# A decoder's mixture of experts: the store of an expert's answers behind the next loads, the transposes one block later

## The chip, the cores and the metric

The kernel runs on one core of one Trainium2 chip as a single launch. Times are device microseconds of that core. TensorE multiplies, VectorE (DVE), ScalarE (ACT) and GpSimd (POOL) work on tiles in the core's memory, and SyncE (SP) issues most of the transfers from and to the chip's main memory. Each engine runs its own list of instructions in order and waits on semaphores for the others. Of three timed runs of the kernel before, the median is 3141.9 us (3138.22 to 3142.24).

## The reference, cut to what matters

The reference is a decoder of two layers over 32 sequences of 256 rows with 256 features. Each layer has a self attention, a cross attention and a feed-forward part. The change lies in the feed-forward part of the first layer, a mixture of 16 experts: a router gives each of the 8192 rows to one expert, an expert takes its first 512 rows, and the others get zero.

```python
cap = -(-n_tok // n_exp)                       # 512
score = jax.nn.softmax(xf @ Wg + bg, axis=-1)
gate = jnp.max(score, axis=-1)
idx = jnp.argmax(score, axis=-1)
...
buf = jnp.zeros((n_exp, cap, d), x.dtype).at[idx, safe_pos].add(jnp.where(keep[:, None], xf, 0.0))
h = jax.nn.relu(jnp.einsum('ecd,edh->ech', buf, W1) + b1[:, None, :])    # 256 -> 1024
y = jnp.einsum('ech,ehd->ecd', h, W2) + b2[:, None, :]                   # 1024 -> 256
out = y[idx, safe_pos] * gate[:, None]
```

## The kernel before

The kernel goes through phases: the first layer's attentions and the router (A), the experts (C), and then the second layer's self attention (D) and the rest (E). In the router each row of an expert has been written to a place in `queue` in main memory. Phase C reads from there, and writes the answers to `expert_out`; phase D gathers them.

Phase C (`phase_c`) computes 16 experts one after the other. An expert has 512 rows and 1024 hidden features, in 8 blocks of 128 hidden features, so there are 128 blocks, numbered n through all experts; n % 8 is a block's place in its expert. The factors are split into a high and a low part, and a product is three products of the parts. For every block TensorE does the up product (`pe_c_up`, six matmuls of 512 columns, L2041) and, for the block three before (`LAG`), the down product (`pe_c_down`, twelve matmuls of 256 columns, L2078 and L2081), which adds into four banks over the expert's eight blocks. So an expert's answers are complete in the third block of the next expert.

Around these, in each block: ACT makes the high part of a pair of weight blocks (L2006 for the up weights on even blocks, L2020 for the down weights on odd ones) and reads the up product's bank twice (`act_c_high` L2050, `act_c_hidden` L2057); POOL makes the low part of the weights (L2012, L2026); DVE makes the low part of the hidden block (`dve_c_low`, L2064). Once per expert DVE adds the bias to the four banks of answers (`dve_c_out`, L2091) into the tile `ex_y`, of which there is one. Beside this DVE runs 160 steps that quantise the weights of a later layer (`dve_weights`, `fp_` tiles, L1743 to L1768), spread over blocks 8 to 119.

The rows of an expert come in row by row (`ex_x`, one tile, L1947), and TensorE turns them: eight transposes into banks 2 and 3 (`pe_c_turn`, L1967), in the block with n % 8 == 3 of the expert before. ACT copies the high part from there (`act_c_x_high`, L1976), DVE subtracts the low part (`dve_c_x_low`, L1983), both one block later. In the fifth expert TensorE, ACT and DVE also make the products of the next phase's positions (`pe_positions`, L2239 and L369), in the same two banks.

The order of the work is written out by hand: `pe_phase_c`, `act_phase_c`, `dve_phase_c` and `pool_phase_c` run over the blocks, and `sp_phase_c` over the experts. SyncE's list for expert e is: the rows of e+1 (after the transposes of e, which read the only tile of rows), the first weights and their bias of e+1 (L1908, L1909, into the tile of e-1, after e-1's last split and last hidden block), the second weights and their bias (L1915, L1916, after e-1's last split and answers), and then the store of the answers of e (`sp_c_out`, L2099), which waits until DVE has them ready. ACT's first split of an expert's weights waits for all four of its loads (`loaded`). DVE does not overwrite the tile of answers until the store before has landed (semaphore `y_out`).

Of the kernel before, what the change touches and what calls it, by code (L numbers as in the profile page):

```python
# [25 lines left out]
E = 16  # L26
# [1821 lines left out]
def pe_weights(c, n):  # L1848

    f, s, bank = c.ff, c.ff.ws, 6 + n % 2  # L1850
    c.pe.wait_ge(s.quant, 10 * (FC, 2 * FC, SLICES)[min(n // 4, 2)])
    c.pe.wait_ge(*c.bank_out[bank])
    if n < 8:
        raw, k, at = f.raw[n // 4], n // 2 % 2, (range(0, 4), range(4, FC))[n % 2]
        for i, rc in enumerate(at):
            m = c.nc.tensor.transpose(c.banks[bank][:, i * P:(i + 1) * P], raw[:, rc, k * P:(k + 1) * P], c.consts.ident[:, :])
    else:
        k = 2 * (n - 8)
        m = turn(c, bank, f.raw[2][:, :, k * P:FI], WIDTHS[k:k + 2])
    m.then_inc(s.turned, 1)  # L1860
    c.bank_out[bank] = (s.copied, n + 1)
# [26 lines left out]
QC, MC = CAP // P, FH // P  # L1888
# [73 lines left out]
def pe_c_turn(c, e, k):  # L1962
    s, r, bank = c.ex.s, c.ex, 2 + k
    c.pe.wait_ge(s.x_in, 16 * (e + 1))
    c.pe.wait_ge(*c.bank_out[bank])
    for q in range(QC):
        m = c.nc.tensor.transpose(c.banks[bank][:, q * P:(q + 1) * P], r.x[:, q, k * P:(k + 1) * P], c.consts.ident[:, :])  # L1967
    m.then_inc(s.turned, 1)
    c.bank_out[bank] = (s.x_low, 2 * e + k + 1)


def act_c_x_high(c, e, k):
    s = c.ex.s
    c.act.wait_ge(s.turned, 2 * e + k + 1)
    c.act.wait_ge(s.up, MC * (e - 1))
    c.nc.scalar.activation(c.ex.x_high[e % 2][:, k, :], c.banks[2 + k][:, :], ACT.Copy).then_inc(s.x_high, 1)  # L1976
# [25 lines left out]
def act_c_up_high(c, j):  # L2002
    s, r, (par, count) = c.ex.s, c.ex, loaded(j)
    c.act.wait_ge(s.w_in[par], count)
    c.act.wait_ge(s.up, 2 * (j - 1))
    c.nc.scalar.activation(r.w1_high[j % 2][:, :, :], up_piece(r, j), ACT.Copy).then_inc(s.w1_high, 1)  # L2006
# [9 lines left out]
def act_c_down_high(c, j):  # L2016
    s, r, (par, count) = c.ex.s, c.ex, loaded(j)
    c.act.wait_ge(s.w_in[par], count)
    c.act.wait_ge(s.down, 2 * (j - 1))
    c.nc.scalar.activation(r.w2_high[j % 2][:, :, :], down_piece(r, j), ACT.Copy).then_inc(s.w2_high, 1)  # L2020
# [9 lines left out]
def pe_c_up(c, n):  # L2030

    s, r, bank = c.ex.s, c.ex, n % 2
    e, m1 = divmod(n, MC)
    c.pe.wait_ge(s.x_low, 2 * e + 2)
    c.pe.wait_ge(s.w1_low, n // 2 + 1)
    c.pe.wait_ge(*c.bank_out[bank])
    w, x = (r.w1_high[n // 2 % 2], r.w1_low[n // 2 % 2]), (r.x_high[e % 2], r.x_low[e % 2])
    cols = slice(m1 % 2 * P, (m1 % 2 + 1) * P)
    for i, (a, b) in enumerate(((0, 0), (0, 1), (1, 0))):
        for k in range(KC):  # L2040
            m = c.nc.tensor.matmul(c.banks[bank][:, :], w[a][:, k, cols], x[b][:, k, :], start=(i + k == 0), stop=(i + k == 3))  # L2041
    m.then_inc(s.up, 1)
    c.bank_out[bank] = (s.hid, n + 1)


def act_c_high(c, n):
    s, r, (e, m1) = c.ex.s, c.ex, divmod(n, MC)
    c.act.wait_ge(s.up, n + 1)
    c.act.wait_ge(s.down, n - LAG)
    c.nc.scalar.activation(r.high[n % (LAG + 1)][:, :], c.banks[n % 2][:, :], ACT.Relu,  # L2050
                           bias=r.b1[e % 2][:, m1:m1 + 1]).then_inc(s.high, 1)


def act_c_hidden(c, n):
    s, r, (e, m1) = c.ex.s, c.ex, divmod(n, MC)
    c.act.wait_ge(s.low, n - 1)
    c.nc.scalar.activation(r.hid[n % 2][:, :], c.banks[n % 2][:, :], ACT.Relu,  # L2057
                           bias=r.b1[e % 2][:, m1:m1 + 1]).then_inc(s.hid, 1)
# [8 lines left out]
def pe_c_down(c, n):  # L2067

    s, r, at = c.ex.s, c.ex, n % (LAG + 1)
    e, m1 = divmod(n, MC)  # L2070
    w = r.w2_high[n // 2 % 2][:, m1 % 2, :], r.w2_low[n // 2 % 2][:, m1 % 2, :]
    c.pe.wait_ge(s.high, n + 1)
    c.pe.wait_ge(s.w2_low, n // 2 + 1)
    for q in range(QC):
        if m1 == 0:
            c.pe.wait_ge(*c.bank_out[4 + q])
        for b in range(2):
            c.nc.tensor.matmul(c.banks[4 + q][:, 0:D], r.high[at][:, q * P:(q + 1) * P], w[b], start=(m1 + b == 0), stop=False)  # L2078
    c.pe.wait_ge(s.low, n + 1)
    for q in range(QC):  # L2080
        m = c.nc.tensor.matmul(c.banks[4 + q][:, 0:D], r.low[at][:, q * P:(q + 1) * P], w[0], start=False, stop=(m1 == MC - 1))  # L2081
    m.then_inc(s.down, 1)
    for q in range(QC):
        c.bank_out[4 + q] = (s.y, QC * e + q + 1)
# [9 lines left out]
def sp_c_out(c, answer, e):  # L2094

    s, y = c.ex.s, c.ex.y
    if e < E - 1:
        c.sp.wait_ge(s.y, QC * (e + 1))
        c.nc.sync.dma_start(answer, y[:, :, :]).then_inc(s.y_out, 16)  # L2099
    else:  # L2100
        c.sp.wait_ge(s.y, QC * e + 2)
        c.nc.sync.dma_start(answer[:, 0:2, :], y[:, 0:2, :]).then_inc(s.y_out, 16)
        c.sp.wait_ge(s.y, QC * (e + 1))
        c.nc.sync.dma_start(answer[:, 2:4, :], y[:, 2:4, :]).then_inc(s.y_last, 16)


def pe_phase_c(c):
    for k in range(KC):
        pe_c_turn(c, 0, k)
    for n in range(BLOCKS + LAG):  # L2110
        if n < BLOCKS:
            pe_c_up(c, n)
        if n % MC == 3 and n // MC + 1 < E:
            for k in range(KC):
                pe_c_turn(c, n // MC + 1, k)
        if n == 4 * MC + 5:
            pe_positions(c)
        if n >= LAG:
            pe_c_down(c, n - LAG)
    for n in range(TURNS):  # L2120
        pe_weights(c, n)


def act_phase_c(c):
    for k in range(KC):
        act_c_x_high(c, 0, k)
    act_c_up_high(c, 0)
    for n in range(BLOCKS):
        if n % 2 == 0 and n // 2 + 1 < PIECES:
            act_c_up_high(c, n // 2 + 1)  # L2130
        if n % 2 == 1:
            act_c_down_high(c, n // 2)
        act_c_high(c, n)
        act_c_hidden(c, n)
        if n % MC == 4 and n // MC + 1 < E:
            for k in range(KC):
                act_c_x_high(c, n // MC + 1, k)
        if n == 4 * MC + 6:
            act_positions(c)
    for n in range(TURNS):  # L2140
        act_weights(c, n)


def dve_phase_c(c):
    for k in range(KC):
        dve_c_x_low(c, 0, k)
    steps = 10 * SLICES
    for n in range(BLOCKS + LAG):
        if n < BLOCKS:
            dve_c_low(c, n)  # L2150
        if n % MC == 4 and n // MC + 1 < E:
            for k in range(KC):
                dve_c_x_low(c, n // MC + 1, k)
        if n >= MC + LAG - 1 and (n - LAG + 1) % MC == 0:
            for q in range(QC):
                dve_c_out(c, (n - LAG + 1) // MC - 1, q)
        for step in range(steps * (n - MC) // (BLOCKS - 2 * MC), steps * (n + 1 - MC) // (BLOCKS - 2 * MC)):
            if 0 <= step < steps:
                dve_weights(c, step)
# [11 lines left out]
def sp_phase_c(c, d):  # L2171
    queue, answer = (d[n].rearrange("(e c p) d -> e p c d", e=E, p=P) for n in ("queue", "expert_out"))
    sp_c_load(c, d, queue[0], 0)
    for e in range(E):
        if e + 1 < E:
            sp_c_load(c, d, queue[e + 1], e + 1)
        if e == 0:
            sp_positions(c, d)
            sp_weights(c, d)
        if e == E - 2:  # L2180
            sp_d_first(c, d)
        sp_c_out(c, answer[e], e)
    c.sp.wait_ge(c.ex.s.y_out, 16 * E)
    c.sp.wait_ge(c.ex.s.y_last, 16)

# [47 lines left out]
def pe_positions(c):  # L2233


    s, r = c.sa.s, c.sa
    c.pe.wait_ge(s.picked, 2)
    c.pe.wait_ge(*c.bank_out[2])
    c.nc.tensor.matmul(c.banks[2][:, 0:P], r.pick[:, :], r.pick[:, :], start=True, stop=True).then_inc(s.met, 1)  # L2239
    c.bank_out[2] = (s.same, 1)  # L2240
    c.pe.wait_ge(c.loaded, 16 * c.loads)
    c.pe.wait_ge(*c.bank_out[3])
    side_matmuls(c, 3, r.wq, r.wk).then_inc(s.joined, 1)
    c.bank_out[3] = (s.both, 1)


def act_positions(c):
    s, r = c.sa.s, c.sa
    c.act.wait_ge(s.met, 1)
    c.nc.scalar.activation(r.same[:, :], c.banks[2][:, 0:P], ACT.Copy).then_inc(s.same, 1)  # L2250
    c.act.wait_ge(s.joined, 1)
    c.nc.scalar.activation(r.both[:, :, :], halves(c.banks[3]), ACT.Copy).then_inc(s.both, 1)
# [839 lines left out]
```

## Time and profile before

| | |
|---|---|
| timed runs, median (range) | 3141.9 us (3138.22 to 3142.24) |
| the profiled execution's own time | 3153.42 us |
| its span, first to last instruction | 3151.7 us |
| busy: TensorE matmuls, weight loads | 2900.5 us (92%), 2133.3 us (68%) |
| busy: DVE, ACT, POOL | 2400.4 us (76%), 1980.9 us (63%), 1499.4 us (48%) |
| mean granted TensorE clock | 0.966 |
| stretch of the experts | about 1312 to 1825 us |

The span is the time from the first to the last instruction of one profiled execution; that execution took 11.5 us more than the median of the timed runs. Shares of the span are means over phases that have different limits, so the views of the stretch of the experts say more on this change than the page. A wait in the list of waits names the engine that waited, what its next instruction writes, and whose end released it.

### The profile page before, as it was taken

How to read it: one execution, taken by the hardware profiler on the slowest of the kernel's cores; microseconds unless marked ns; L12 is line 12 of the kernel's file. 1: busy time of each engine (PE TensorE's matmuls, PEld its weight loads, DVE VectorE, ACT ScalarE, POOL GpSimd, SP SyncE). 2: the span in 40 equal slices, each digit the busy share in tenths (PEclk: the TensorE clock that was granted, in tenths of full speed). 3: DMA queues.
4: the chain of work that ended last, by engine and by line, in shares of the span. 5: the costliest groups of instructions: out<-in, count | busy, mean ns of one | idle time of the engine just before them, and what ended most of it. 6: DMA issues, size and time to landing. Idle time of an engine off the chain costs nothing. (4 is left out here: it accounts for less than half of the span.)

```text
span 3151.7 us, 58593 instructions
## 1 busy us (share of the span) xinstructions
PE 2900.5 (92%) x21366; PEld 2133.3 (68%) x21366; DVE 2400.4 (76%) x5069; ACT 1980.9 (63%) x3574; POOL 1499.4 (48%) x2051
## 2 busy tenths in 40 slices
PE   6899999999999999778878889799999999999998
PEld 3666666666666667667767766577777777777766
DVE  4788888888888876354545478479899899898886
ACT  5788888888888874344545534356556556556553
POOL 4477777777777763332323364123333333333332
PEclk8999999999999999898888989899999999999999
DMA  8987777888877774623232354653553554454330
GB/s 156 159 115 125 111 107 113 116 115 115 122 113 107 107 104 106 202 97 112 84 126 84 118 156 141 151 124 72 82 89 69 82 89 69 82 89 67 60 52 18
DMA packets 303535, 331.00 MB, mean 105 GB/s; under 512 B 36534, under 2 KB 280102, under 8 KB 303248
## 3 DMA queue, kind: packets, MB, share of 16 engines
q1 hardware_dynamic: 288848, 303.19, 52.4%
q0 software_dynamic: 6144, 15.68, 2.1%
q10 hardware_dynamic: 8256, 8.39, 0.8%
q8 instruction: 170, 2.79, 0.4%
q14 instruction: 117, 0.96, 0.1%
HBM read 110.60 MB, written 65.08 MB: 56 GB/s over the span
## 5 line engine op out<-in xcount | busy, mean ns | idle before, releaser
L655 DVE TENSOR_REDUCE xa_mx<-bank 128x2 f32<-128x512 f32 x1024 | 663.6, 685 | 157.7 <-PE bank L645 151.0
L734 ACT ACTIVATE xa_p<-bank 128x512 f32<-128x512 f32 x1024 | 567.8, 600 | 280.4 <-PE bank L724 260.2
L2064 DVE TENSOR_TENSOR ex_hl<-ex_h,ex_hh 128x512 fp32r<-128x512 f32 x128 | 91.1, 711 | 251.1 <-ACT ex_h L2057 250.7
L1085 ACT ACTIVATE xa_p<-bank 128x384 f32<-128x384 f32 x512 | 231.1, 495 | 67.0 <-PE bank L1073 63.6
L753 PE MATMUL bank<-xa_p,xa_v 128*32 128x256 f32 x4096 | 268.5, 385 | 5.0 <-DVE xa_p L743 4.1
L1094 POOL TENSOR_SCALAR_AFFINE_SELECT xa_p<-xa_p 128x256 f32<-128x256 f32 x512 | 204.5, 424 | 82.8 <-ACT xa_p L1085 82.6
L2050 ACT ACTIVATE ex_hh<-bank,ex_b 128x512 fp32r<-128x512 f32 x128 | 88.1, 688 | 241.9 <-PE bank L2041 241.0
L645 PE MATMUL bank<-xa_ks,xa_qs 96*128 96x256 bf16 x1024 | 189.8, 277 | 32.7 <-DMA xa_qs<-xa_pq 17.8
L2026 POOL TENSOR_TENSOR ex_w2l<-ex_w,ex_w2h 128x512 fp32r<-128x512 f32 x64 | 83.4, 1303 | 264.6 <-ACT ex_w2h L2020 264.6
L743 DVE TENSOR_SCALAR xa_p<-xa_p 128x1024 f32<-128x1024 f32 x256 | 185.1, 744 | 26.5 <-ACT xa_p L734 26.5
L1766 POOL TENSOR_TENSOR fp_v<-fp_v,fp_p 128x1408 f32<-128x1408 f32 x31 | 98.6, 3179 | 210.3 <-DVE fp_v L1757 210.3
L724 PE MATMUL bank<-ex_w,xa_ks 99*128 99x256 bf16 x1024 | 186.6, 274 | 6.5 <-ACT xa_p L734 1.3
L724 PE MATMUL bank<-xa_qs,xa_ks 99*128 99x256 bf16 x1024 | 173.2, 274 | 19.9 <-DMA xa_qs<-xa_row 13.6
L753 PEld LDWEIGHTS bank<-xa_p,xa_v 128*32 128x32 f32 x4096 | 111.7, 109 | 104.8 <-issue 35.4
L645 PE MATMUL bank<-xa_ks,ex_w 96*128 96x256 bf16 x1024 | 176.2, 273 | 4.2 <-DVE xa_mx L655 2.6
L2672 PE MATMUL bank<-ff_wg,fe_xnt 128*128 128x352 f32 x512 | 173.9, 463 | 0.7 <-ACT fe_xnt L2665 0.7
L2672 PE MATMUL bank<-ff_wu,fe_xnt 128*128 128x352 f32 x512 | 172.2, 463 | 0.6 <-ACT fe_g L2690 0.6
L615 PE MATMUL bank<-ff_wd,fe_ht 128*128 128x256 f32 x744 | 165.6, 379 | 0.0
L1073 PE MATMUL bank<-ex_w 96*128 96x256 f16 (+1 forms) x1024 | 154.3, 250 | 5.9 <-ACT xa_p L1085 5.2
L615 PEld LDWEIGHTS bank<-ff_wd,fe_ht 128*128 128x128 f32 x744 | 141.3, 190 | 24.2
L1036 POOL TENSOR_TENSOR ra_parts<-ra_sine,ra_parts 128x512 f16<-128x512 f32 x128 | 145.3, 1155 | 15.9 <-ACT ra_parts L1028 15.9
L645 PEld LDWEIGHTS bank<-xa_ks,xa_qs 96*128 96x128 bf16 x1024 | 78.7, 98 | 104.9 <-DVE xa_mx L655 62.5
(320 smaller groups left out, 7661.2 us busy)
## 6 DMA issues: line engine op xcount, KB each, us to landing
ex_w<-ra_parts SPq DMA_DIRECT2D x384, 128.0 KB, 4.6
xa_ks<-xa_pk SPq DMA_DIRECT2D x384, 128.0 KB, 4.8
ex_w<-in_L_ffn_W SPq DMA_DIRECT2D x32, 1024.0 KB, 7.0
xa_qs<-xa_pq SPq DMA_DIRECT2D x192, 128.0 KB, 6.7
ex_w<-xa_pq SPq DMA_DIRECT2D x192, 128.0 KB, 4.3
ra_x<-in_x SPq DMA_DIRECT2D x32, 256.0 KB, 9.7
xa_ctx<-in_ctx_t SPq DMA_DIRECT2D x64, 128.0 KB
queue<-zeros ACTq DMA_DIRECT2D x4, 2048.0 KB, 11.3
```

The costliest lines, as they stand in the source:

```text
L615: m = c.nc.tensor.matmul(ps[:, tc * D:(tc + 1) * D], left[:, k, tc * P:(tc + 1) * P], right[:, k, :], start=(k == 0), stop=(k == chunks - 1))
L645: m = c.nc.tensor.matmul(ps[:, tc * S:(tc + 1) * S], c.xa.q_stack[par][0:STACK3, h, tc * P:(tc + 1) * P], c.xa.k_stack[par][0:STACK3, h, : ...
L655: c.nc.vector.tensor_reduce(c.xa.row_max[:, :, n], halves(c.banks[2 + n % 2]), AX.X, ALU.max).then_inc(s.max_taken, 1)
L724: m = c.nc.tensor.matmul(ps[:, kc * S:(kc + 1) * S], c.xa.k_stack[par][:, h, kc * P:(kc + 1) * P], c.xa.q_stack[par][:, h, :], start=True, ...
L734: c.nc.scalar.activation(c.xa.p_beside[:, n // 2 % 4, :, n % 2, :], halves(c.banks[n % 2]), ACT.Exp, scale=SCALE).then_inc(s.exp, 1)
L743: c.nc.vector.tensor_scalar(p, p, 1.0, math.exp(-DEPTH), ALU.min, ALU.max).then_inc(s.clipped, 1)
L753: m = c.nc.tensor.matmul(bank[WIDE * quad:WIDE * quad + WIDE, at + q0:at + S], v[:, kc, 4 * g + quad, :], p(4 * g + quad, kc), start=(kc = ...
L1036: c.nc.gpsimd.tensor_tensor(r.parts[:, kind, 1, which], r.sine[:, kind, which], r.parts[:, kind, 0, which], ALU.subtract).then_inc(s.low, 1)
L1073: m = c.nc.tensor.matmul(ps[:, kc * S:kc * S + S - kc * P], r.k_stack[par][:, h, kc * P:(kc + 1) * P], r.q_stack[par][:, h, kc * P:S], sta ...
L1085: c.nc.scalar.activation(c.xa.p_after[:, n // 2 % 4, n % 2, 0:S + P], c.banks[n % 2][:, 0:S + P], ACT.Exp, scale=1.0 / math.sqrt(2.0 * DH) ...
L1094: c.nc.gpsimd.affine_select(out=diagonal, in_=diagonal, compare_op=ALU.is_ge, fill=0.0, base=0, pattern=[[0, TC], [1, P]], channel_multipl ...
L2672: m = c.nc.tensor.matmul(c.banks[bank][:, 0:HALF], c.ff.xn_t[:, k, tc * P:(tc + 1) * P], w[:, k, cols], start=(k == 0), stop=(k == KC - 1))
```

## The change

It has two edits. In `sp_phase_c` the store of an expert's answers is issued one expert later in SyncE's list: in the turn of expert e, behind the loads of e+1, stands the store of e-1; the last two stores follow each other at the end. In the lists of TensorE, ACT and DVE the transposes of the next expert's rows, their copies and their subtractions, and the position products, stand one block later each.

```diff
--- before.py
+++ after.py
@@ -2110,10 +2110,10 @@
     for n in range(BLOCKS + LAG):
         if n < BLOCKS:
             pe_c_up(c, n)
-        if n % MC == 3 and n // MC + 1 < E:
+        if n % MC == 4 and n // MC + 1 < E:
             for k in range(KC):
                 pe_c_turn(c, n // MC + 1, k)
-        if n == 4 * MC + 5:
+        if n == 4 * MC + 6:
             pe_positions(c)
         if n >= LAG:
             pe_c_down(c, n - LAG)
@@ -2132,10 +2132,10 @@
             act_c_down_high(c, n // 2)
         act_c_high(c, n)
         act_c_hidden(c, n)
-        if n % MC == 4 and n // MC + 1 < E:
+        if n % MC == 5 and n // MC + 1 < E:
             for k in range(KC):
                 act_c_x_high(c, n // MC + 1, k)
-        if n == 4 * MC + 6:
+        if n == 4 * MC + 7:
             act_positions(c)
     for n in range(TURNS):
         act_weights(c, n)
@@ -2148,7 +2148,7 @@
     for n in range(BLOCKS + LAG):
         if n < BLOCKS:
             dve_c_low(c, n)
-        if n % MC == 4 and n // MC + 1 < E:
+        if n % MC == 5 and n // MC + 1 < E:
             for k in range(KC):
                 dve_c_x_low(c, n // MC + 1, k)
         if n >= MC + LAG - 1 and (n - LAG + 1) % MC == 0:
@@ -2179,7 +2179,9 @@
             sp_weights(c, d)
         if e == E - 2:
             sp_d_first(c, d)
-        sp_c_out(c, answer[e], e)
+        if e:
+            sp_c_out(c, answer[e - 1], e - 1)
+    sp_c_out(c, answer[E - 1], E - 1)
     c.sp.wait_ge(c.ex.s.y_out, 16 * E)
     c.sp.wait_ge(c.ex.s.y_last, 16)
```

How the change moves SyncE's list is seen behind the last of the phase's first loads. The rows are of the two programs compared, with buffer numbers (`ex_w11` is the first weights' buffer 1) and waits. Semaphores are taken over from earlier phases and keep their names: `ra_pv` counts DVE's finished answers, `ra_idx` the transposes, `ra_score` and `ra_low` the split first weights and the hidden blocks, `ra_qs_in1` the split second weights.

```order
 L1833 DMA wx1_Wv<-in_L1_xattn_Wv 64x256
-L2099 DMA expert_out<-ex_y 128x4x256 [waits ra_pv]
 L1947 DMA ex_x<-queue 128x4x256 [waits ra_idx]
 L1908 DMA ex_w10<-in_L0_ffn_W1 128x2x1024 [waits ra_score,ra_low]
 L1909 DMA ex_b10<-in_L0_ffn_b1 128x8
-L1915 DMA ex_w20<-in_L0_ffn_W2 128x8x256 [waits ra_qs_in1]
+L1915 DMA ex_w20<-in_L0_ffn_W2 128x8x256 [waits ra_pv,ra_qs_in1]
 L1916 DMA ex_b20<-in_L0_ffn_b2 128x256
-L2099 DMA expert_out<-ex_y 128x4x256 [waits ra_pv]
+L2099 DMA expert_out<-ex_y 128x4x256
 L1947 DMA ex_x<-queue 128x4x256 [waits ra_idx]
```

The rows and the first weights of the third expert no longer stand behind the store of the first expert's answers; that store, and the wait for DVE's answers with it, stands at the second weights.

On TensorE the transposes of the second expert's rows move as follows (between the two pieces lies a down product, left out here).

```order
 L2041 MATMUL bank1<-ex_xh0,ex_w1l1 128x512 x2
-L1967 MATMUL bank2<-ident,ex_x 128x128 [waits ra_v]
-L1967 MATMUL bank2<-ident,ex_x 128x128 x3
-L1967 MATMUL bank3<-ident,ex_x 128x128 x4
 L2078 MATMUL bank4<-ex_w2h0,ex_hh0 128x256 [waits ra_qs_in1,ra_ks_in1]
...
 L2041 MATMUL bank0<-ex_xh0,ex_w1l0 128x512 x2
+L1967 MATMUL bank2<-ident,ex_x 128x128 [waits ra_v]
+L1967 MATMUL bank2<-ident,ex_x 128x128 x3
+L1967 MATMUL bank3<-ident,ex_x 128x128 x4
 L2078 MATMUL bank4<-ex_w2h0,ex_hh1 128x256 [waits ra_ks_in1]
```

The same eight transposes, with the same wait for the rows (`ra_v`), stand one up product and one down product later. In the other experts it is the same.

## Rows read from the trace of the kernel before

**Rows 1.** The page: the span, and TensorE's granted clock in 40 slices.

```profile
span 3151.7 us, 58593 instructions
...
PEclk8999999999999999898888989899999999999999
```

**Rows 2.** Waits, 1312 to 1825 us: total us, times, longest.

```profile
DVE ex_hl L2064 <- ACT ex_h L2057: 250.7, 106, 11.3
...
PE bank L1967 <- DMA ex_x<-queue: 103.7, 15, 13.7
...
PE bank L2041 <- POOL ex_w1l L2012: 2.6, 1, 2.6
```

**Rows 3.** SyncE's queue in order of time: start, us, instruction, about 1446 us.

```profile
1446.39 0.37 SPq L2099 DMA_DIRECT2D expert_out<-ex_y  x1
1446.80 0.51 SPq L1947 DMA_DIRECT2D ex_x<-queue  x1
...
1449.03 0.48 SPq L1915 DMA_DIRECT2D ex_w<-in_L_ffn_W  x1
1449.55 1.46 SPq L1916 DMA_DIRECT2D ex_b<-in_L_ffn_b  x1
```

**Rows 4.** TensorE in order of time, first products of four blocks.

```profile
1444.28 0.63 PE L2041 MATMUL bank<-ex_xh,ex_w1h 128*128 128x512 f32 x2
...
1455.89 0.62 PE L2041 MATMUL bank<-ex_xh,ex_w1h 128*128 128x512 f32 x2
...
1458.71 0.63 PE L2041 MATMUL bank<-ex_xh,ex_w1h 128*128 128x512 f32 x2
...
1464.05 0.40 PE L2041 MATMUL bank<-ex_xh,ex_w1h 128*128 128x512 f32 x1
```

**Rows 5.** TensorE in order of time: transposes, idle time before them in brackets.

```profile
1325.62 1.03 PE L1967 MATMUL bank<-ident,ex_x 128*128 128x128 f32 x8
...
1355.97 0.48 PE L1967 MATMUL bank<-ident,ex_x 128*128 128x128 f32 x1 [6.75 <-DMA ex_x<-queue]
...
1451.57 1.97 PE L1967 MATMUL bank<-ident,ex_x 128*128 128x128 f32 x8 [5.74 <-DMA ex_x<-queue]
...
1774.68 0.69 PE L1967 MATMUL bank<-ident,ex_x 128*128 128x128 f32 x2 [6.61 <-DMA ex_x<-queue]
```

**Rows 6.** Windows: us, busy PE, PEld, DVE, ACT, POOL, clock, DMA share, GB/s.

```profile
1355.97:1360.10 4.13, 4.13 (x20) 4.13 (x21) 0.00 (x0) 0.00 (x0) 0.00 (x0) 0.50 1.06 367
...
1746.70:1769.20 22.50, 21.37 (x135) 18.96 (x133) 15.46 (x23) 14.90 (x25) 9.16 (x7) 1.00 0.07 21
1778.80:1801.30 22.50, 22.50 (x140) 20.34 (x139) 12.77 (x19) 14.27 (x24) 9.34 (x7) 0.97 0.29 101
```

**Rows 7.** DVE, POOL and ACT in order of time, fourth expert to fifth.

```profile
1444.95 1.41 DVE L2091 TENSOR_TENSOR ex_y<-bank,ex_b 128x256 f32<-128x256 f32 x4
1445.19 1.27 POOL L2026 TENSOR_TENSOR ex_w2l<-ex_w,ex_w2h 128x512 fp32r<-128x512 f32 x1 [1.81 <-ACT ex_w2h L2020]
...
1446.45 0.68 ACT L2057 ACTIVATE ex_h<-bank,ex_b 128x512 f32<-128x512 f32 x1
...
1447.02 0.63 ACT L2006 ACTIVATE ex_w1h<-ex_w 128x512 fp32r<-128x512 f32 x1
...
1458.63 1.08 ACT L1976 ACTIVATE ex_xh<-bank 128x512 fp32r<-128x512 f32 x2
...
1459.39 1.28 DVE L1983 TENSOR_TENSOR ex_xl<-bank,ex_xh 128x512 fp32r<-128x512 f32 x2
```

**Rows 8.** Line L1916, the second weights' bias: issues, and their landing.

```profile
L1916 SPq DMA_DIRECT2D ex_b<-in_L_ffn_b x16: 579/1719/2909, 1303.8 to 1771.8; - x16
...
DMA to landing us min/median/max: 7.2/8.6/9.4
```

**Rows 9.** Lines L1753 and L2064, 1312 to 1825 us: ns min/median/max.

```profile
L1753 DVE TENSOR_SCALAR fp_p<-fp_v x16: 290/1272/1444, 1365.0 to 1786.2; 128x256 int32<-128x256 int32 x12, 128x352 int32<-128x352 int32 x4
...
L2064 DVE TENSOR_TENSOR ex_hl<-ex_h,ex_hh x128: 678/695/1786, 1321.5 to 1813.6; 128x512 fp32r<-128x512 f32 x128
```

## The prediction

> **What bounds the kernel now.** I read the page first: the span and the row of TensorE's granted clock over 40 slices [rows 1]. From slice 17 to 24, where the experts lie (about 1312 to 1825 us), six of eight digits are 8; of the other 32 only two are. So something there stops TensorE at intervals. The second view is the list of waits of that stretch alone [rows 2]: TensorE's only large wait is the transposes' wait for the rows of the next expert (`ex_x` from `queue`), 103.7 us in 15 times; its wait for a split weight is 2.6 us, once. DVE waits longer, but for ACT, 250.7 us in 106 pieces, and ACT for TensorE, so they are followers. The third view is the list of the DMA queue in time [rows 3]: SyncE issues an expert's store at 1446.39, as soon as DVE has added the bias, and 0.4 us behind it the rows of the next expert but one. Those rows are wanted at once: one block takes 2.82 us [rows 4], the transposes stand in the block in which the store is issued, and the rows land about 4.7 us after their issue (1446.80 to 1451.5). The fourth view is TensorE's timeline [rows 5]: at 1451.57 the transposes start after 5.74 us of idle time, in every expert but the first two. The stall is therefore a queue order: the rows cannot be asked for before the previous answers are ready, because SyncE sits in the wait for those answers.
>
> The stall has a second price. The transposes take 1.97 us after it, and 1.03 us at 1325.62, where there was none [rows 5]. The windows say why [rows 6]: in the 4.13 us after a stall the granted clock is 0.50, which is the 1.2 GHz level, and in a stretch of 22.5 us without one it is 1.00, the 2.4 GHz level.
>
> **The change, part by part.**
>
> *The store moves behind the loads.* SyncE then waits for the answers of expert e-1 not at the store but at the second weight matrix of expert e+1, which had to wait for the same answers before (its bias tile is still read by them). Nothing has to wait longer. What is freed is the rows: those of e+2 now follow the store of e-1, and their own wait (that the tile's last reader, the transposes of e+1, is through) ends in the same expert's fifth block. They are issued more than half an expert, and landed some 16 us, ahead of their use. The first weight matrix gets ahead too: it waits for expert e-1's last hidden block only, some three blocks before the answers are ready. Behind the second matrix, with its wait, now stand its bias, the store and the rows of e+2; who waits for each is taken up below.
>
> What goes: waits 2 to 15. The first of the 15 is the start of the phase, the longest at 13.7 us, and stays. 103.7 - 13.7 = 90.0 us [rows 2], 6.43 us each.
>
> What goes with it, the low clock: from the start of the third expert's transposes to that of the last, 1355.97 to 1774.68, lie 13 experts, 418.71 us [rows 5]. Their 13 waits are 90.0 - 6.75 = 83.25 us (all but the one that ends at 1355.97). One expert holds the position products as well; there two blocks start 5.34 us apart rather than 2.82 [rows 4], so 2.52 us. An expert without a stall is seen once: from 1325.62 to the start of the wait at 1355.97 - 6.75 = 1349.22, which is 23.60 us, and 8 x 2.82 + 1.03 gives 23.59. So 418.71 - 83.25 - 2.52 - 13 x 23.60 = 26.1 us are the half clock, 2.01 us for each stall. Over 14 stalls: 28.1 us.
>
> *The transposes go one block later.* TensorE does the same matmuls in another order; no instruction is added. The transposes' readers (two copies on ACT, two subtractions on DVE) move one block with them, and the position products too. Cost: nothing, if the operands of the next expert are ready in time. Working with the start of the block in which the answers become ready as zero (1444.28 in the trace, the first of [rows 4]; DVE is done at 1444.95 + 1.41 = 1446.36 [rows 7], 2.1 us later): the next expert's first product stands five blocks and one set of transposes later, at 5 x 2.82 + 1.03 = 15.1 us. The block two after it starts at 2 x 2.82 + 1.03 = 6.67 us; its products take half a block, 1.4, and ACT reads them twice in 2 x 0.68, which is 9.4 us. ACT's two copies take 1.08 us, to 10.5, and DVE's subtractions end 1.0 us behind them (1460.67 against 1459.71 in [rows 7]), at 11.5 us. That leaves 3.6 us; before, one block more. The cover is gone only if DVE runs further behind than that, and then each microsecond beyond costs 14.
>
> *The weights.* This is what is late next, because SyncE's whole batch was spread over a stall before and no longer is. ACT's first split of the next expert's weights waits for all four loads. It can start at 10.5 us; it begins to cost TensorE time when it starts later than 15.1 - 0.63 - 1.27 = 13.2 us (ACT's split, then GpSimd's [rows 7]; the other path, over ACT's two readings of a bank, gives 15.1 - 0.63 - 2 x 0.68 = 13.1). The second matrix is issued at about 2.1 us and its bias, the last of the four, 0.6 us later (0.52 in [rows 3]). The bias lands 7.2 to 9.4 us after its issue, in 16 cases [rows 8]. From both sides: 2.7 + 7.2 = 9.9 us, and 2.7 + 9.4 = 12.1 us. Before, the rows and the first matrix lay ahead of it on the queue, and now neither does, so I take the lower end. Either end is below 13.1: cost 0. Should it land 2 us beyond the worst row, it costs 1.0 us x 14 = 14 us, which I keep for the range; it gives no gain, as nothing waits for these loads now.
>
> *The store, later by the length of two loads.* It asked for nothing but the answers, and the one that waits for it within the phase, DVE's overwriting of the one answer tile, comes an expert (23.6 us) after they were ready. At expert 14 the twelve loads of the next phase are issued ahead of one store; at 0.5 to 0.8 us each (an estimate from the 0.37 to 0.52 us of [rows 3]) that is 6 to 10 us, so the store is issued by about 15 us, and DVE wants the tile at 23.6 + 0.7 = 24.3. Cost 0, and at worst one expert loses a few us, once. The last two stores come as before.
>
> *Traffic beside dense work.* Before, the loads ran mostly during the stall; now they run under dense blocks. The last expert shows both together: with 101 GB/s moved, TensorE is busy 22.50 of 22.50 us [rows 6]. Cost 0.
>
> **The sum.** 90.0 + 28.1 = 118.1 us. Against the profiled execution, 3153.4 us (its span 3151.7 [rows 1]), that is 3035.3 us. The median of the timed runs, 3141.9, is 11.5 us lower than the profiled one; I take the difference from it: 3141.9 - 118.1 = 3024 us. This is also a floor: TensorE then runs 8 x 2.82 + 1.03 in every expert with nothing between.
>
> **The rivals.**
>
> 1. *The weights take the place of the rows.* For it: the margin is 1.0 to 3.2 us (13.1 against 12.1 and 9.9), and the order now puts them last. Against it: less traffic ahead of them, and no wait of ACT for a load in the list today. Price by the 2 us above: 3024 + 14 = 3038 us; at 4 us beyond the worst row, 3.0 x 14 = 42, 3066 us.
>
> 2. *DVE becomes the bound, and the kernel is slower.* In dense stretches DVE is busy 15.46 of 22.5 us [rows 6], and part of that is waiting: the same instruction L1753 takes 0.29 us or 1.27 to 1.44 us, and L2064, 0.695 at the median, has taken 1.786 [rows 9]. GpSimd's subtractions take 1.27 us [rows 7]. If in the denser phase every one of them were held, an expert would cost DVE 8 x 1.786 + 11.4 x 1.44 (160 quantising steps over 14 experts) + 2.7 = 33.4 us. The price against today: the expert is now 32.0 us (23.60 + 6.43 + 2.01), so 1.4 x 14 = 20 us slower, 3162 us. It decides from the point where DVE's work in an expert passes 32.0 us. Against it: GpSimd works only 8 x 1.27 = 10.2 us in an expert, so it cannot hold DVE for more than that; 15.5 + 10.2 = 25.7 us at the very most, 2.1 us above the 23.6, 30 us in all, 3054 us. And the dense stretches of before already run at that pace with every such meeting in them.
> The Trainium skill ("SBUF — State Buffer", section "SBUF: two separate sides") states that DVE and GpSimd share one port pair as an exclusive lock: who comes second stands still for the other's whole instruction. The trace agrees, by L1753's two durations above; by that rule alone, with every instruction second, the case of 3162 us would hold.
>
> 3. *The rows are still late.* If the rows were issued no earlier and only the later block helped, each wait would shrink by one block: 14 x 2.82 = 39 us, 3102 us. Against it: in the order of the changed program, as printed with the change, the rows of e+2 stand ahead of everything that waits for the answers of e.
>
> **How the numbers follow.** The forecast as it stands, 3016 to 3032 us (scatter of the timed runs is 4 us, and the half-clock term may vary by a few): 0.80. Weights late, 3032 to 3066: 0.10. DVE partly in the way, about 3054: 0.04. Rows still late, 3102: 0.03. DVE the bound, slower: 0.01; something in the phases behind that eats it all: 0.02, half of it on either side of no change. The range of 3016 to 3046 us holds the first case and over half of the second. A measurement of this kernel tells no change from one of over 0.2% (6 us): faster 0.97, same 0.015, slower 0.015.
>
> **What would show it.** In the profile after: the line of TensorE waiting for `ex_x` holds one wait of about 13.7 us, not 15; the transposes take 1.03 us; the page's clock digits read 9 through slices 18 to 23; one expert's transposes follow the last's by 23.6 us; and the stretch is some 118 us shorter, while the phases on both sides keep their lengths. Wrong would be: a new wait of ACT L2006 for a load (rival 1), DVE's L2064 starting long after its ACT input (rival 2), or stalls that remain at the transposes (rival 3).

## The result, and the profile after

The changed kernel takes 3029.57 us (median of four runs, 3024.65 to 3031.25), against 3142.07 us (3138.22 to 3143.7) for the kernel before on the same chip. The ratio is 0.9641, with a 95% interval of 0.9624 to 0.9658, so 107 to 118 us less. A second set of five rounds gave 3030.06 against 3148.38 us, 0.9618 (0.9604 to 0.9632), a difference of 118.3 us. The prediction was 3024 us.

The page of the kernel after shows the span, and TensorE's granted clock in 40 slices; [rows 1] are the same two of before.

```profile
span 3029.5 us, 58607 instructions
...
PEclk7999999999999999989999998999999999999999
```

The profiled executions differ by 3153.42 - 3031.25 = 122.2 us. Where that lies is read off TensorE's timeline, at the first and the last up product of the experts. In these rows stand start, duration, engine, line, what is written and read, and in brackets the idle time just before. First before, then after.

```profile
1317.31 1.19 PE L2041 MATMUL bank<-ex_xh,ex_w1h 128*128 128x512 f32 x2 [2.64 <-POOL ex_w1l L2012]
...
1811.61 0.62 PE L2041 MATMUL bank<-ex_xh,ex_w1l 128*128 128x512 f32 x2
```

```profile
1314.40 1.19 PE L2041 MATMUL bank<-ex_xh,ex_w1h 128*128 128x512 f32 x2 [2.65 <-POOL ex_w1l L2012]
...
1689.73 0.62 PE L2041 MATMUL bank<-ex_xh,ex_w1l 128*128 128x512 f32 x2
```

The stretch was 494.30 us and is 375.33 us: 118.97 us less. (The second matmul of the last row starts 0.23 us further on; with it the lengths are 494.52 and 375.56, as they are given below.) Ahead of the stretch 1317.31 - 1314.40 = 2.9 us went, in the phase before, which the change leaves alone; in the ten traces whose phase before is the same, the first up product starts anywhere from 1308.75 to 1317.31 us. Behind it, from the last row to the end of the span, 3151.7 - 1811.61 = 1340.1 became 3029.5 - 1689.73 = 1339.8 us. So the gain is in the experts, and no phase behind gave any of it back.

Of TensorE's waits in the phase, which [rows 2] showed before, these two are left in the list of waits from 1310 to 1700 us (total us, times, longest); from 1330 to 1690 us it has none:

```profile
PE bank L1967 <- DMA ex_x<-queue: 14.0, 1, 14.0
...
PE bank L2041 <- POOL ex_w1l L2012: 2.6, 1, 2.6
```

Fourteen of fifteen stalls are gone; the start of the phase is left. In SyncE's queue, which [rows 3] showed before, the loads no longer lie behind the store:

```profile
1359.94 0.37 SPq L1908 DMA_DIRECT2D ex_w<-in_L_ffn_W  x1
1360.36 0.47 SPq L1909 DMA_DIRECT2D ex_b<-in_L_ffn_b  x1
1370.46 0.37 SPq L1915 DMA_DIRECT2D ex_w<-in_L_ffn_W  x1
1370.87 0.58 SPq L1916 DMA_DIRECT2D ex_b<-in_L_ffn_b  x1
1371.50 0.44 SPq L2099 DMA_DIRECT2D expert_out<-ex_y  x1
1373.72 0.37 SPq L1947 DMA_DIRECT2D ex_x<-queue  x1
```

The first weights go out 10 us before the answers are ready, the store about 1 us after them, and then the rows, as soon as the transposes that read their tile are through. TensorE's timeline shows those transposes at 1.03 us with no idle time before them, in this expert and in the last:

```profile
1372.19 0.62 PE L2041 MATMUL bank<-ex_xh,ex_w1l 128*128 128x512 f32 x2
1372.66 1.03 PE L1967 MATMUL bank<-ident,ex_x 128*128 128x128 f32 x8
...
1658.15 1.03 PE L1967 MATMUL bank<-ident,ex_x 128*128 128x128 f32 x8
```

Two experts as windows, from transposes to transposes (columns as in [rows 6]):

```profile
1349.07:1372.66 23.59, 23.59 (x154) 21.46 (x153) 14.89 (x26) 15.73 (x26) 10.63 (x9) 1.00 0.44 139
1372.66:1396.24 23.58, 23.58 (x154) 21.44 (x153) 16.50 (x27) 15.71 (x26) 10.67 (x9) 1.00 0.46 140
```

TensorE is busy in all of each window, at a granted clock of 1.00, while 140 GB/s come in beside it.

### The profile page after: what moved, and what is told of

Read it like the earlier page. It is cut to its first block and busy times, and to the rows that moved or that the text cites. A ratio compares the mean times of both kernels' runs of the same rounds, so it can differ in the third digit from the quotient of the medians.

```text
span 3029.5 us, 58607 instructions
## 1 busy us (share of the span) xinstructions
PE 2867.5 (95%) x21366; PEld 2106.4 (70%) x21366; DVE 2386.7 (79%) x5069; ACT 1983.0 (65%) x3574; POOL 1499.4 (49%) x2051
## 5 line engine op out<-in xcount | busy, mean ns | idle before, releaser
L2064 DVE TENSOR_TENSOR ex_hl<-ex_h,ex_hh 128x512 fp32r<-128x512 f32 x128 | 88.8, 694 | 145.3 <-ACT ex_h L2057 145.0
L724 PE MATMUL bank<-xa_qs,xa_ks 99*128 99x256 bf16 x1024 | 173.3, 274 | 19.8 <-DMA xa_qs<-xa_row 13.1
L2026 POOL TENSOR_TENSOR ex_w2l<-ex_w,ex_w2h 128x512 fp32r<-128x512 f32 x64 | 85.0, 1328 | 120.9 <-ACT ex_w2h L2020 120.9
```

The costliest lines, as they stand in the source:

```text
L724: m = c.nc.tensor.matmul(ps[:, kc * S:(kc + 1) * S], c.xa.k_stack[par][:, h, kc * P:(kc + 1) * P], c.xa.q_stack[par][:, h, :], start=True, ...
```

## The experiments

**Each edit alone.** The theory: the gain is the queue order, and the later block gives and costs nothing. The rival: the later block is what lets the rows arrive, or both are needed.

First run: the order of SyncE's list alone, the transposes in their old block.

```diff
-        sp_c_out(c, answer[e], e)
+        if e:
+            sp_c_out(c, answer[e - 1], e - 1)
+    sp_c_out(c, answer[E - 1], E - 1)
```

> Only the store moves behind the loads; the transposes, copies and subtractions stay one block earlier, as in the kernel before. Theory (the stall is SyncE's order alone): the rows land some 16 us ahead of their use, so one block earlier does not matter, and the time is that of the changed kernel, 3024 to 3034 us, with one wait for the rows left of 15. Rival (the later block carries a part of the gain): 14 x 2.82 = 39 us of it are lost, about 3069 us, with waits of some 3 us at the transposes.

Measured: 3028.8 us (3026.2 to 3030.74), ratio 0.9625 (0.9609 to 0.9641) to 3145.95 us of before in that set. The list of waits, and one expert:

```profile
PE bank L1967 <- DMA ex_x<-queue: 13.7, 1, 13.7
```

```profile
1348.35:1371.79 23.44, 23.44 (x154) 21.33 (x153) 15.88 (x28) 15.60 (x26) 10.76 (x9) 1.00 0.44 141
```

The order alone takes all the stalls away. An expert is 23.44 us long, 0.14 less than with both edits, and the stretch is 373.60 us (375.56). So the later block gives nothing and costs 2.0 us. The cause stands in TensorE's and DVE's timelines. Here the changed kernel, in the block behind an expert's last down product; DVE's row is its reading of the four banks of answers:

```profile
1368.97 1.41 DVE L2091 TENSOR_TENSOR ex_y<-bank,ex_b 128x256 f32<-128x256 f32 x4
...
1369.92 0.28 PE L2078 MATMUL bank<-ex_w2h,ex_hh 128*128 128x256 f32 x1
1370.04 0.28 PE L2078 MATMUL bank<-ex_w2l,ex_hh 128*128 128x256 f32 x1
1370.15 0.34 PE L2078 MATMUL bank<-ex_w2h,ex_hh 128*128 128x256 f32 x1
1370.33 0.28 PE L2078 MATMUL bank<-ex_w2l,ex_hh 128*128 128x256 f32 x1
1370.45 0.38 PE L2078 MATMUL bank<-ex_w2h,ex_hh 128*128 128x256 f32 x1
1370.66 0.29 PE L2078 MATMUL bank<-ex_w2l,ex_hh 128*128 128x256 f32 x1
```

And the same block with the order alone, where the transposes stand ahead of this down product:

```profile
1347.63 1.41 DVE L2091 TENSOR_TENSOR ex_y<-bank,ex_b 128x256 f32<-128x256 f32 x4
...
1348.35 1.03 PE L1967 MATMUL bank<-ident,ex_x 128*128 128x128 f32 x8
1349.14 0.36 PE L2078 MATMUL bank<-ex_w2h,ex_hh 128*128 128x256 f32 x1
1349.34 0.28 PE L2078 MATMUL bank<-ex_w2l,ex_hh 128*128 128x256 f32 x1
1349.46 0.28 PE L2078 MATMUL bank<-ex_w2h,ex_hh 128*128 128x256 f32 x1
```

The first down product of an expert writes the banks that DVE is reading. In the changed kernel it begins at 1369.68, while DVE reads until 1370.38, and the first matmul into the third and into the fourth bank is held: the next one starts 0.18 and 0.21 us behind it rather than 0.12, together 0.15 us. In the old place the transposes cover that time: DVE is through at 1349.04, before the down product starts at 1349.14. It is so throughout: in the changed kernel the two matmuls are held in all 15 down products that follow a reading of the banks, and with the order alone in one, that of the last expert (0.18 and 0.21 us behind 1679.48 and 1679.78), where no transposes stand.

Second run: the later block alone, SyncE's list as before.

```diff
-        if n % MC == 3 and n // MC + 1 < E:
+        if n % MC == 4 and n // MC + 1 < E:
             for k in range(KC):
                 pe_c_turn(c, n // MC + 1, k)
```

> Only the transposes and what reads them move one block later; the store stays ahead of the loads. Theory: the rows land when they did, TensorE has one block more to do until then, so each of 14 waits shrinks from 6.43 to about 3.6 us: 14 x 2.82 = 39 us, and if 3.6 us of idle time still lower the clock, 3142 - 39 = 3102 us with transposes of 1.97 us; if they don't, 28 us more are gone, 3074 us, with transposes of 1.03 us. Rival (the block's place is without effect on its own): 3142 us.

Measured: 3100.33 us (3097.13 to 3111.04), 0.9852 (0.9836 to 0.9869). From the list of waits, and TensorE's timeline at two stalls:

```profile
PE bank L1967 <- DMA ex_x<-queue: 64.6, 15, 13.7
```

```profile
1384.83 1.97 PE L1967 MATMUL bank<-ident,ex_x 128*128 128x128 f32 x8 [3.67 <-DMA ex_x<-queue]
...
1504.98 1.10 PE L1967 MATMUL bank<-ident,ex_x 128*128 128x128 f32 x8 [3.51 <-DMA ex_x<-queue]
```

The fourteen waits are (64.6 - 13.7) / 14 = 3.6 us each, one block less than the 6.43 of before. The stretch is 451.76 us, 42.8 less: 39.1 by the waits. The rows are still late, as the prediction's third rival had it (3102 us): this kernel is that rival. Of the two edits the order of the queue carries the gain, and the block could have stayed.

**The half clock by itself.** The theory: the low clock after a stall costs 28 us over 14 stalls, and it goes when TensorE is kept at work in the stall. The rival: the slow products after a stall come from the loads that land then. The kernel before, with 44 transposes of the identity into a bank that is free, ahead of the wait for the rows.

```diff
+    if e > 1 and k == 0:
+        c.pe.wait_ge(*c.bank_out[6])
+        for _ in range(44):
+            c.nc.tensor.transpose(c.banks[6][:, 0:P], c.consts.ident[:, :], c.consts.ident[:, :])
     c.pe.wait_ge(s.x_in, 16 * (e + 1))
```

> The kernel before, with 44 transposes of the identity into an idle bank ahead of the wait for the rows in 14 experts (about 5.7 us at 0.129 us each): the result is not used. Theory (the half clock after a stall is a price of its own, 2.0 us each): the rows land no earlier, but the transposes take 1.03 us and the clock stays at 1.00, so 28 us are gained, about 3114 us. Rival (the slower matmuls after the stall are not the clock's doing, or cost nothing): 3142 us.

Measured: 3117.0 us (3113.6 to 3121.84), 0.9911 (0.9895 to 0.9928), 29 us less than before. The stretch is 466.90 us, 27.6 less. TensorE's timeline at one stall, and two windows, one around it and one of 4.13 us behind it (clock and DMA share are the third and second figure from the end):

```profile
1340.71 5.03 PE L1967 MATMUL bank<-ident 128*128 128x128 f32 x44 [0.26 <-DVE ex_y L2095]
...
1346.65 1.09 PE L1971 MATMUL bank<-ident,ex_x 128*128 128x128 f32 x8 [0.92 <-DMA ex_x<-queue]
```

```profile
1341.00:1356.00 15.00, 14.08 (x106) 13.11 (x105) 6.49 (x11) 5.82 (x11) 3.37 (x4) 1.00 0.67 220
1346.65:1350.78 4.13, 4.13 (x30) 3.87 (x31) 0.00 (x0) 0.17 (x1) 0.00 (x0) 1.00 1.03 369
```

The rows come no earlier; the wait is filled. Yet the transposes that follow take 1.09 us, not 1.97, and in the 4.13 us behind the wait the clock is 1.00 with 369 GB/s moved, where [rows 6] had 0.50 with 367. So the loads are not what makes the products slow: the second price of the stall comes from TensorE's standing still, and its size is as predicted.

**How late the weights may be.** Theory: the limit is where the prediction put it, ACT's first split 13.1 us after the block in which the answers get ready. Rival: the next expert depends on something earlier on the path, and any delay costs. The changed kernel with the second weights held back until ACT has read a hidden block further: the sixth of the expert in the first run, the seventh in the second (+ 6).

```diff
         c.sp.wait_ge(s.y, QC * (e - 1))
+        if e > 1:
+            c.sp.wait_ge(s.hid, MC * (e - 1) + 5)
         sp_down_weights(c, d, e)
```

> The changed kernel, with the second weights of the next expert issued later: they also wait for the hidden block that follows the one in which the answers become ready (from expert 2 on). In the prediction's count that is about 5.8 us instead of 2.1, and the last bias lands 6.8 to 7.1 us after it (as in the changed kernel's trace), at 12.6 to 12.9 us, against the limit of 13.1. Theory (the limit is right): no cost, 3024 to 3034 us. Rival (the limit lies near where the loads landed already, about 9 us): up to 3.8 us x 14 = 53 us more, about 3080 us.

> The same, one block later still: the second weights issued at about 9.4 us, their bias landed at 16.2 to 16.5 us, 3.1 to 3.4 us beyond the limit. Theory: TensorE now waits 3 us or more in every expert, 14 x 3.1 to 3.4 = 43 to 48 us, 3072 to 3078 us, and up to 28 us more if the clock falls again, 3100 us; ACT L2006 waits for a load. Rival (the limit is later than counted): about 3029 us.

Measured: 3028.86 us (3025.67 to 3032.21) and 3091.84 us (3090.18 to 3097.23), against 3030.06 us for the changed kernel in the same set. The waits of the first, and then of the second:

```profile
ACT ex_w1h L2008 <- DMA ex_b<-in_L_ffn_b: 30.4, 14, 2.6
...
PE bank L2043 <- POOL ex_w1l L2014: 2.6, 1, 2.6
```

```profile
ACT ex_w1h L2008 <- DMA ex_b<-in_L_ffn_b: 82.7, 14, 6.3
...
PE bank L2043 <- POOL ex_w1l L2014: 44.6, 15, 3.6
```

In the first, ACT waits 30.4 / 14 = 2.2 us per expert, so its split starts at about 10.5 + 2.2 = 12.7 us, and TensorE waits no more than at the start of the phase. In the second it waits 5.9 us, to 16.4 us, and TensorE (44.6 - 2.6) / 14 = 3.0 us. It waits only 0.7 us in the expert with the position products, so (42.0 - 0.7) / 13 = 3.2 us in each of the others. That puts the limit at 16.4 - 3.2 = 13.2 us, where the prediction had 13.1 to 13.2. TensorE's waits are 42 us of the second kernel's loss of 61.8; the stretch grew by 440.28 - 375.56 = 64.7. Most of the other 20 to 23 us is the clock again: behind such a wait the first products take longer, as 0.92 us against the usual 0.62, and the granted clock in the window behind it is 0.60, with only 33 GB/s moved.

```profile
1357.60 0.70 PE L2043 MATMUL bank<-ex_xh,ex_w1h 128*128 128x512 f32 x2 [3.28 <-POOL ex_w1l L2014]
1358.14 0.92 PE L2043 MATMUL bank<-ex_xl,ex_w1h 128*128 128x512 f32 x2
```

```profile
1357.60:1361.00 3.40, 3.40 (x13) 2.92 (x14) 3.37 (x4) 2.96 (x6) 2.71 (x2) 0.60 0.29 33
```

**Another order of the same queue.** Theory: whatever stands behind the store's wait is what comes late. The rows of e+2 go ahead of the store of e, and the weights stay behind it; the transposes stand in the later block.

```diff
@@ sp_c_load
-        sp_c_x(c, queue, e)
...
@@ sp_phase_c
...
+        if e + 2 < E:
+            sp_c_x(c, queue[e + 2], e + 2)
         sp_c_out(c, answer[e], e)
```

> Transposes as in the changed kernel, but on SyncE only the rows go ahead of the store: the order is both weights of e+1, the rows of e+2, the store of e. The first weights stay behind the wait for the answers, as before. Theory (the rows alone are what was late): 3024 to 3036 us; the weights' last bias lands about 12 to 13.3 us after the block in which the answers become ready begins (before: 13.3 to 14.9 with the rows ahead of it), against a limit of 13.1, so hardly any cost. Rival (the first weights getting ahead carries a part): ACT waits for a load in every expert and the time is over 3043 us (1 us x 14).

Measured: 3032.24 us (3029.23 to 3034.05), 0.9641 (0.9625 to 0.9657). Its waits:

```profile
ACT ex_w1h L2005 <- DMA ex_b<-in_L_ffn_b: 32.6, 14, 3.3
...
PE bank L2040 <- POOL ex_w1l L2011: 3.9, 4, 2.6
```

Now the weights' bias is what ACT waits for, 2.3 us per expert; that is inside the margin found above but for three times, 1.3 us in all (the 2.6 are the start of the phase). The stretch is 378.08 us, 2.5 longer than in the changed kernel. By its median this kernel can't be told from the changed one.

**The changed kernel again, and two versions beyond it.** To see the sum against a second set of runs, the changed kernel was timed in five rounds.

> The changed kernel once more, five rounds, for a narrower difference from the kernel before on one chip. The trace of the experts' stretch says 119 us; the prediction said 118. If the sum is right, 117 to 121 us; if the timed runs of before have less of the stall than the profiled one, 113 us or less.

Measured: 3030.06 us (3023.45 to 3032.27), the set told at the start.

Two things are left in the phase: the position products, which stretch one block by 2.52 us, and the start. In the first of two tries the position products move behind the last expert, and the first rows and weights go ahead of the router's last two stores.

```diff
-        if n == 4 * MC + 6:
-            pe_positions(c)
         if n >= LAG:
             pe_c_down(c, n - LAG)
+    pe_positions(c)
...
@@ phase_c
     sp_c_x(c, d["queue"].rearrange("(e c p) d -> e p c d", e=E, p=P)[0], 0)
+    sp_up_weights(c, d, 0)
+    sp_down_weights(c, d, 0)
+    for name, t in (("slots", c.rt.slots_t), ("gates", c.rt.gates_t)):
+        c.nc.sync.dma_start(d[name].rearrange("(n p) -> n p", p=P), t).then_inc(c.rt.s.stored, 16)
     c.sp.wait_ge(c.rt.s.stored, 32)
```

> The changed kernel with two things more: the first expert's rows are loaded ahead of its weights rather than behind them, and the position products stand behind the last expert, where TensorE is idle. Theory: the start of the phase is bounded by the rows' landing, then four steps; about 2.7 us shorter with the rows first (then the weights' last bias ends it), and the 2.5 us of the position products are hidden: 5 us less than the changed kernel, about 3024 us where that one is 3029, too near to be told apart except in the trace. Rival: both places are covered by other waits, no gain.

Measured: 3025.05 us (3023.23 to 3031.46), 0.9611 (0.9597 to 0.9624). The stretch is 372.96 us, 2.6 less, by the position products. The start gained nothing:

```profile
1307.56 1.94 PE L1965 MATMUL bank<-ident,ex_x 128*128 128x128 f32 x8 [13.93 <-PEq L2194]
```

The idle time before the first transposes is as long as in the changed kernel (14.0). Only its releaser is another one: the barrier at the head of the phase, which waits until the two stores have landed, and these were now last. The second try starts from the queue order alone, moves the position products as above, and issues the two stores, then the first rows, then the first weights.

```diff
     sp_c_x(c, d["queue"].rearrange("(e c p) d -> e p c d", e=E, p=P)[0], 0)
+    sp_up_weights(c, d, 0)
+    sp_down_weights(c, d, 0)
     c.sp.wait_ge(c.rt.s.stored, 32)
```

> The store behind the loads, the transposes in their old block, the position products behind the last expert, and at the start of the phase the order slots and gates, first rows, first weights (the run before had the rows first but the slots last, and the barrier waits for the slots' landing). From first to last up product: 373.6 us as with the store alone, less 2.5 for the position products, 371.1 us. Theory on the start: TensorE's idle time before the first transposes (13.7 to 14.0 us in all runs so far) shrinks by some 4 us, and the first product, then bounded by the last bias of the weights, comes about 3 us earlier. In all some 5 us under the store alone, about 3024 us. Rival: the start is bounded by something else still, and its length stays.

> The store behind the loads alone once more, beside the run above on one chip. In the traces the stretch from first to last up product was 373.6 us with the store alone and 375.6 with both edits; the transposes, where they stood before, cover the wait of the next expert's first down products for DVE's reading of the answers' banks. Theory: 2 us less than the changed kernel, 3028 us, 373.6 us in the trace; rival: the 2.0 us were chance, 375.6 us in the trace.

Measured: 3024.19 us (3020.9 to 3026.82), 0.9614 (0.9601 to 0.9627), and 3029.61 us (3025.63 to 3033.05), 0.9632 (0.9619 to 0.9645), for the queue order alone in the same set. The start:

```profile
1300.84 1.97 PE L1967 MATMUL bank<-ident,ex_x 128*128 128x128 f32 x8 [8.67 <-DMA ex_x<-queue]
...
1310.67 1.19 PE L2041 MATMUL bank<-ex_xh,ex_w1h 128*128 128x512 f32 x2 [7.87 <-POOL ex_w1l L2012]
```

The wait for the rows is 5.3 us shorter, and the first up product's wait for the split weights 5.2 us longer. The wait moved; from the end of the work before to the first up product it is 18.5 us here and 18.6 with the queue order alone. What remains is the 2.4 us of the position products (371.09 against 373.45 in the stretch). This is the lowest median measured, 5.4 us under the queue order alone, but the traces explain about half of that, and the intervals overlap. That the queue order alone is 2.0 us shorter than both edits is seen in the stretch twice (373.60 and 373.45 against 375.56 and 375.56); the timed runs, with medians of 3028.8 and 3029.61 against 3029.57 and 3030.06, can't tell them apart.

## Why the prediction was right, and where it was not

*The stall.* Fourteen waits, 90.0 us, were to go, and went. That the order does it, and not the later block, was the prediction's reading of [rows 3]; the two kernels with one edit each show it.

*The half clock.* 28.1 us were taken; keeping TensorE at work in the stall, with nothing else changed, gave 29. The stretch says slightly more: 494.52 - 373.60 = 120.9 us with the order alone, of which 90.0 are waits, so 30.9 us, 2.2 for each stall rather than 2.01. But not all of that is the clock. A wait is counted from the time when the last product ahead of it has drained, that is, has put out its last results; without a wait the next one starts earlier. In the changed kernel the pair at 1372.19 takes 0.62 us and the transposes start 0.47 us behind its start, so about 0.15 us of each stall, 2.1 us in all, is such a drain, which neither the waits nor the half clock of the sum held. That leaves 28.8 us, an estimate from these rows, and the term of 28.1 stands.

*The length of an expert without a stall.* This step was off: 23.60 us was called a floor, but an expert takes 23.44. The transposes' 1.03 us in [rows 5] is the time until the last of them has drained; the next product starts before that, so they cost 23.44 - 8 x 2.82 = 0.88 us. The prediction's check by a second way, 23.60 seen once before against 8 x 2.82 + 1.03, did not catch it, as the 23.60 ran until the product ahead of the wait had drained. The same 0.16 us for each of 14 experts, 2.2 us, is most of the 2.8 us by which the sum came out too small (118.1 against 120.9). The 23.58 of the changed kernel agrees with the 23.60 by chance only: it is 22.56 + 0.88 + 0.14.

*The transposes one block later.* The step "Cost: nothing" missed. It asked whether the operands of the next expert would be ready in time, and they were. It did not ask what the transposes had covered where they stood: the down product's wait for DVE's reading of the banks. That is 0.14 us per expert, 2.0 us in all. The two misses are of opposite sign and nearly cancel, which is luck: 120.9 - 2.0 = 118.9 us in the trace, against 118.1 predicted.

*The weights.* Cost 0, as taken. The limit, worked out as 13.1 to 13.2 us, was found at 13.2. The bias, for which 9.9 to 12.1 us after the block's start were bounds and the lower end was taken, is earlier still: in the block that starts at 1368.30 it is issued at 1370.87 and lands at 1377.21, 8.9 us after that start. Line L1916 in the changed kernel:

```profile
L1916 SPq DMA_DIRECT2D ex_b<-in_L_ffn_b x16: 573/582/1379, 1300.6 to 1656.4; - x16
...
DMA to landing us min/median/max: 6.0/6.4/8.9
```

It lands 6.4 us after its issue at the median, where [rows 8] had 8.6: with less queued ahead of it, as the prediction argued for the lower end, though not by how much. What the first rival had wrong was its price. A wait of 3.0 us at the split weights, the mean of 14, costs 4.4 us, since the clock falls there too: the prediction's 42 us for that case were 61.8 when it was made to happen.

*DVE as the bound.* It was not. DVE is busy 14.89 and 16.50 of 23.6 us, in the two windows above. The quantising step L1753 still takes from 0.28 up to 1.44 us: GpSimd was at work when 11 of its 16 began, and each of these ended 0.15 to 0.21 us after GpSimd's instruction. That agrees with the exclusive port of the Trainium skill ("SBUF — State Buffer", section "SBUF: two separate sides": of a GpSimd and a DVE instruction that both need the shared port pair, who comes second stands still for the other's whole instruction). But those steps have room. The one on the path was not held in the changed kernel:

```profile
L2064 DVE TENSOR_TENSOR ex_hl<-ex_h,ex_hh x128: 679/693/773, 1318.6 to 1691.7; 128x512 fp32r<-128x512 f32 x128
```

Its longest is 0.773 us, against 1.786 in [rows 9]. That is not the denser phase's doing: the kernel with the order alone, just as dense, had 1.780 us in one trace and 0.752 in the other, with stretches of 373.60 and 373.45 us. So whether such meetings occur changes from trace to trace, and they did not decide the time.

*The clock digits.* 9 was foretold for slices 18 to 23; they are 9 in slices 19 to 24 and 8 in slice 18, whose slice holds the start of the phase with its one wait left.

*The median.* By the profiled executions, 122.2 us went, 118.97 of them in the experts. The medians of the first set give 112.5 us, those of the second 118.3. The medians of before in the four sets are 3142.07, 3145.95, 3148.38 and 3145.3, those of the changed kernel 3029.57 and 3030.06. So the 5.6 us between forecast and result lie with the level the difference was taken from, and not in a term of the sum; what part of that is scatter stays open.

## What to carry to other kernels

Look through a queue that issues in order for the instruction whose wait ends last, and read what stands behind it: those transfers are late however early their data was free, and here the price of such a stall was its length and the slow clock behind it. Before an instruction that waits is moved, ask two things of each place: what it waits for, and which neighbour's wait its own time has been covering. And a margin found by arithmetic can be measured: hold the transfer back by one step and by two, and see between which of them the bound engine begins to wait.

## What the runs showed of the hardware that was not expected

A short stall doesn't lower the clock each time. In the kernel with the later block alone the 14 stalls are 2.85 to 4.30 us long. Behind 8 of them the transposes take 1.97 us, all at the half clock (the 1.2 GHz level), and behind the others 1.09 to 1.63. The length does not sort them: behind a stall of 3.33 us the transposes take 1.97 us, and behind one of 3.95 us 1.10. The two rows shown there differ by 0.16 us of idle time, with 390 and 417 GB/s moved behind them, and by 0.87 us in what follows. What decides it was not found.
